# A decoder layer on one core: the first stage and the projection as one region, with the projection one block behind its queries

### Which function is being tuned?

```python
Q, K, V = split(x @ W_in.T + b_in, 3)
Q, K = rope(Q, 512), rope(K, 512)                 # the first 512 features are turned
A = sum(K / max(norm(K), 1e-12) * V, axis=tokens)  # one row of 1024 per batch
x = layernorm(x + (A * Q) @ W_out.T + b_out + x)
x = layernorm(x + causal_attention(x, ctx, ctx))   # 16 heads of 64
x = layernorm(x + ffn(x))                          # 8 experts of rank 64: W1, W2, V, U
```

### Which lines change?

The two stages become one function with one block. The split weights have one pair of buffers `w_hi, w_lo` of [P, 2, C, D] for both halves of the work. The query and output weights are split beside the context, as the expert weights were: each of the 32 tiles of the first part now handles one tile of weights (before, every second one did), and the parts go to HBM. In the last tile, each chunk of K and V weights that TensorE has finished with is overwritten by a chunk of projection weights. The projection of block n-1 runs after the queries of block n. The blocks of x use `block_hi/lo`, block 1 alone `xt_hi/lo`. Cut to its core:

```diff
+        w_hi = shared.sb("fr_w_hi", [P, 2, C, D], F32R)
+        w_lo = shared.sb("fr_w_lo", [P, 2, C, D], F32R)
...
+                def begin(t, kind):
+                    sp.wait_ge(ck_lo_ready, t * 2 + 1)
                     sp.dma_start(ck_raw, ctx_t[bass.ds(t * P, P), :]).then_inc(ck_loaded, 16)
+                    sp.wait_ge(cv_low_ready, t + 1)
+                    sp.dma_start(cv_raw.rearrange("p (e n) -> p e n", e=2),
...
+                    store_rows(t * 2, k_hi_d, k_lo_d, t)
+                    sp.wait_ge(ck_lo_ready, t * 2 + 2)
+                    sp.dma_start(raw, weight_rows(kind, t)).then_inc(ck_loaded, 16)
...
+                def end(t):
+                    store_rows(t * 2 + 1, w_hi_d, w_lo_d, t)
...
+                def load_weight(half, i, loaded):
+                    rows = slice((half * C + i) * P, (half * C + i + 1) * P)
+                    sp.dma_start(w_hi[:, half, i, :].bitcast(F32), w_hi_d[rows, :]).then_inc(loaded, 16)
+                    sp.dma_start(w_lo[:, half, i, :].bitcast(F32), w_lo_d[rows, :]).then_inc(loaded, 16)
...
+                    with sp.Fori(low, high) as pair:
+                        for u in range(2):
+                            load(pair * 2 + u, u)
+                            end(pair * 2 + u - 2)
+                            begin(pair * 2 + u - 1, kinds[u])
+                end(TILES - 2)
+                begin(TILES - 1, "u")
+                sp.wait_ge(x_lo_ready, TILES + 1)
+                load_block(0)
...
+                for i in range(C):
+                    if i == C // 2:
+                        end(TILES - 1)
+                    if i < C - 1:
+                        sp.wait_ge(w_free, i + 1)
+                    else:
+                        sp.wait_ge(k_ready, TILES)
+                    load_weight(0, i, wq_loaded[i])
+                sp.wait_ge(rot_read, TILES + 1)
+                load_angles(0)
+                sp.wait_ge(block_lo_ready, 1)
+                load_block(1)
+                for i in range(C):
...
+                    load_weight(1, i, wo_loaded)
             @block.scalar
...
+                context(TILES - 1)
+                act.wait_ge(ck_lo_ready, ROWS + 1)
+                act.wait_ge(cv_low_ready, TILES + 1)
+                split_block(0, block_hi)
                 square(TILES - 1)
...
+                queries(0)
+                act.wait_ge(v_ready, TILES + 1)
+                split_block(1, xt_hi)
...
             @block.gpsimd
...
+                def context(t):
+                    rows(t * 2)
+                    values(t)
+                    rows(t * 2 + 1)
...
+                context(TILES - 1)
+                for stored in (ck_hi_stored, ck_lo_stored):
+                    pool.wait_ge(stored, 16 * ROWS + 16)
+                split_block(0, block_hi, block_lo)
                 root(TILES - 1)
+                split_block(1, xt_hi, xt_lo)
             @block.tensor
...
+                def queries(n, hi, lo):
+                    pe.wait_ge(block_lo_ready, n + 1)
...
+                            if n is first_block and i == 0:
+                                pe.wait_ge(wq_loaded[k], 32)
...
+                tiles_but_first(last_batch)
+                pe.sem_inc(o_read, 2)
+                queries(first_block, block_hi, block_lo)
+                sum_tokens(last_batch)
+                queries(1, xt_hi, xt_lo)
+                pe.wait_ge(wo_loaded, 32 * C)
+                project(0, 0)
+                project(0, 1)
+                transpose(0)
+                with pe.Fori(2, BLOCKS) as n:
+                    queries(n, block_hi, block_lo)
+                    transpose(n * 2 - 3)
+                    project(n - 1, 0)
+                    project(n - 1, 1)
+                    transpose(n * 2 - 2)
+                transpose(TILES - 3)
+                project(BLOCKS - 1, 0)
+                project(BLOCKS - 1, 1)
+                transpose(TILES - 2)
+                transpose(TILES - 1)
             @block.vector
...
+                with dve.Fori(2, BLOCKS) as n:
+                    scaled_lo(n - 1)
+                    rotate(n // BPB, n)
+                    columns_lo(n * 2 - 3)
+                    residual_norm(n * 2 - 2)
+                    residual_norm(n * 2 - 1)
+                    columns_lo(n * 2 - 2)
+                scaled_lo(BLOCKS - 1)
```

More of the change, by code:

```diff
@@ L32 @@
 TILES = B * S // P
-ROW_TILES = 3 * TILES // 2
 TPB = S // P
@@ new lines, in stage_front @@
+        shared = Ctx(nc, sems, stage)
+        KV = 2 * D
+        N = 2 * P
+        BLOCKS = B * S // N
+        BPB = S // N
+        w_hi = shared.sb("fr_w_hi", [P, 2, C, D], F32R)
+        w_lo = shared.sb("fr_w_lo", [P, 2, C, D], F32R)
+        xt_raw = shared.sb("fr_xt_raw", [P, 2, C, P])
+        bq = shared.sb("pr_bq", [P, C])
+        a_cur = shared.sb("pr_a_cur", [P, C])
+        stats = shared.sb("pr_stats", [P, 2, 6])
+        mv, minus_half = shared.sb("pr_mv", [P, 4]), shared.sb("fr_minus_half", [P, 1])
@@ new lines, in stage_front @@
+        n2 = shared.sb("kv_n2", [P, 1])
+        rinv = shared.sb("kv_rinv", [P, 1])
+        ones = shared.sb("kv_ones", [P, 1])
+        with ExitStack() as early:
+            c = Ctx(nc, sems, early)
+            w_raw = c.sb("kv_w_raw", [P, 2, D])
+            ck_raw, cv_raw = w_raw[:, 0, :], w_raw[:, 1, :]
+            ck_hi, ck_lo = c.sb("kv_ck_hi", [P, S], F32R), c.sb("kv_ck_lo", [P, S], F32R)
+            xt_hi = c.sb("fr_xt_hi", [P, 2, C, P], F32R)
+            xt_lo = c.sb("fr_xt_lo", [P, 2, C, P], F32R)
+            bias = c.sb("kv_bias", [P, KV])
+            cs = c.sb("kv_cos_sin", [P, 2, 2, HALF])
+            rot = c.sb("kv_rot", [P, 4, HALF])
+            k_rows = c.sb("kv_k_rows", [P, D])
+            v_rows = c.sb("kv_v_rows", [P, D])
+            acc = c.sb("kv_acc", [P, D])
+            junk = c.sb("kv_junk", [P, D], BF16)
+            cv_parts = c.sb("kv_cv_parts", [P, 2 * TPB, VCOLS], BF16)
+            ps_k = c.ps("kv_ps_k", [P, D])
+            ps_v = c.ps("kv_ps_v", [P, D])
+            ps_a = c.ps("kv_ps_a", [P, C])
@@ new lines, in stage_front @@
+        c = Ctx(nc, sems, stage)
+        block_hi = c.sb("pr_xt_hi", [P, 2, C, P], F32R)
+        block_lo = c.sb("pr_xt_lo", [P, 2, C, P], F32R)
+        cols = c.sb("pr_cols", [P, 2, D], F32R)
+        rows = c.sb("pr_rows", [P, 2, D])
+        q_t = c.sb("pr_q_t", [P, C, N])
+        angles = c.sb("pr_cs", [P, 2, 2, N])
+        turned = c.sb("pr_rot", [P, 2, 2, N])
+        y_hi = c.sb("pr_y_hi", [P, C, N], F32R)
+        y_lo = c.sb("pr_y_lo", [P, C, N], F32R)
+        bo = c.sb("pr_bo", [P, D])
@@ L127, in stage_kv @@
+        cols_hi, cols_lo = cols[:, 0, :], cols[:, 1, :]
+        xr, x1_rows = rows[:, 0, :], rows[:, 1, :]
+        ps_q = c.ps("pr_ps_q", [P, C, N])
+        ps_o = c.ps("pr_ps_o", [P, D])
+        ps_t = c.ps("pr_ps_t", [P, C, P])
         w_loaded = [c.sem(f"kv_w_loaded{i}") for i in range(2)]
@@ L210, in _ @@
                 sp.wait_ge(w_lo_ready, PIECES)
[L211 to L228, removed]
[L229 to L231 removed]
+                begin(0, "q")
@@ new lines, in _ @@
+                for low, high, kinds in ((1, 4, "qq"), (4, 5, "qo"), (5, 8, "oo"), (8, 9, "o1"), (9, 12, "11"),
+                                         (12, 13, "1v"), (13, 14, "vv"), (14, 15, "vu"), (15, 16, "uu")):
+                    with sp.Fori(low, high) as pair:
[4 more added lines that the diff above has]
+                end(TILES - 2)
@@ new lines, in _ @@
+                load_angles(1)
+                sp.wait_ge(q_ready, C)
+                with sp.Fori(1, BLOCKS - 1) as n:
+                    sp.wait_ge(block_lo_ready, n + 1)
+                    load_block(n + 1)
+                    load_rows(n * 2 - 2)
+                    load_angles(n + 1)
+                    load_rows(n * 2 - 1)
+                for t in range(TILES - 4, TILES):
+                    load_rows(t)
+                for stored in (ck_hi_stored, ck_lo_stored):
+                    sp.wait_ge(stored, 16 * ROWS + 16)
@@ L257, in values, with split_block, columns, store_columns @@
                                    ACT.Copy).then_inc(cv_mid_ready, 1)
+                def context(t):
+                    rows(t * 2)
+                    values(t)
+                    rows(t * 2 + 1)
+                def split_block(n, hi):
+                    act.wait_ge(block_loaded, n * 32 + 32)
+                    if not isinstance(n, int) or n > 1:
+                        act.wait_ge(q_ready, n * (C // 2))
+                    act.activation(hi[:, :, :, :].rearrange("p j c s -> p (j c s)"),
+                                   xt_raw[:, :, :, :].rearrange("p j c s -> p (j c s)"), ACT.Copy
+                                   ).then_inc(block_hi_ready, 1)
+                def columns(t):
+                    act.wait_ge(t_ready, t + 1)
+                    act.wait_ge(cols_hi_stored, t * 16 + 16)
```

(181 more changed lines are left out.)

369 lines of the change are left out of this document (74 added, 295 removed).

### What does the profiler show before the change?

The page is one execution under the profiler, slowest core; times in us unless marked ns, Lnnn a source line. Parts: engine busy times, 40 slices in busy tenths (PEclk is TensorE's granted clock), DMA queues, the critical chain, the costliest instruction groups (busy, mean ns, idle before and its releaser), DMA issues. The chain is left out here.

```text
span 3296.4 us, 56890 instructions
## 1 busy us (share of the span) xinstructions
PE 3109.4 (94%) x18944; PEld 2580.5 (78%) x18944; DVE 1972.2 (60%) x3804; ACT 1095.4 (33%) x1697; POOL 1373.9 (42%) x685
## 2 busy tenths in 40 slices
PE   6999999994999999999599999999987999999997
PEld 4888888884888888888477777777776888888886
DVE  4555555554333333333477777777764888888887
ACT  3322222223122122122277777777761000000000
POOL 2654555451232232232277777777762222222221
PEclk9999999996999999999799999999998999999998
DMA  6665555554333333332566666666675111112111
GB/s 215 220 217 207 199 201 204 205 186 153 115 121 110 120 121 114 123 118 89 138 170 169 171 168 166 163 169 170 171 222 216 70 65 64 70 59 75 58 70 38
DMA packets 261911, 469.69 MB, mean 142 GB/s; under 512 B 84048, under 2 KB 150224, under 8 KB 261584
## 3 DMA queue, kind: packets, MB, share of 16 engines
q1 hardware_dynamic: 185632, 400.17, 39.5%
q10 hardware_dynamic: 71600, 51.91, 4.7%
q0 software_dynamic: 4608, 16.78, 1.3%
HBM read 308.75 MB, written 159.78 MB: 142 GB/s over the span
## 5 line engine op out<-in xcount | busy, mean ns | idle before, releaser
L952 POOL TENSOR_TENSOR at_w_lo<-at_w_full,at_w_hi 128x1152 f16<-128x1152 f32 x256 | 610.9, 2386 | 283.7 <-ACT at_w_hi L937 282.2
L933 ACT ACTIVATE at_w_full<-at_ps_s 128x512 f32<-128x512 f32 (+3 forms) x768 | 364.8, 486 | 251.3 <-PE at_ps_s L1012 170.8
L1034 PE MATMUL at_ps_o<-at_v_parts,at_w_hi 128*128 128x195 bf16 x2304 | 410.0, 248 | 0.0
L1032 PE MATMUL at_ps_o<-at_v_parts,at_w_lo 128*128 128x130 bf16 x2304 | 391.8, 223 | 1.4 <-POOL at_w_lo L952 1.4
L982 PE MATMUL at_ps_m<-at_k_twice,at_q_split 128*128 128x512 f32 (+2 forms) x768 | 332.6, 435 | 36.0 <-DMA at_k_twice<-k_hi_d 21.9
L1080 DVE CUSTOM_DVE_ANT_0 at_masked<-at_ps_m,at_mask_q 128x384 bf16<-128x384 f32 (+3 forms) x512 | 267.5, 523 | 129.8 <-PE at_ps_m L982 92.5
L71 PE MATMUL pr_ps_q<-pr_xt_hi,pr_w_hi 128*128 128x256 f32 x1024 | 294.3, 287 | 28.4 <-DVE pr_w_lo L718 28.4
L1427 DVE SCALAR_TENSOR_TENSOR ff_vx<-ff_h_x,ff_w 128x1024 bf16<-128x1024 f32 x256 | 315.5, 1232 | 4.5
L937 ACT ACTIVATE at_w_hi<-at_w_full 128x1152 f16<-128x1152 f32 x256 | 298.1, 1164 | 8.1
L72 PE MATMUL pr_ps_q<-pr_xt_lo,pr_w_hi 128*128 128x256 f32 x1024 | 291.7, 285 | 0.0
L73 PE MATMUL pr_ps_q<-pr_xt_hi,pr_w_lo 128*128 128x256 f32 x1024 | 291.6, 285 | 0.0
(11 more groups left out here) (153 smaller groups left out, 7347.2 us busy)
## 6 DMA issues: line engine op xcount, KB each, us to landing
at_k_twice<-k_hi_d SPq DMA_DIRECT2D x128, 256.0 KB, 5.3
v_parts_d<-kv_cv_parts SPq DMA_DIRECT2D x32, 780.0 KB, 6.7
at_v_parts<-v_parts_d SPq DMA_DIRECT2D x64, 390.0 KB, 3.1
kv_xt_raw<-in_x_t SPq DMA_DIRECT2D x32, 512.0 KB, 5.5
kv_w_raw<-in_ctx_t SPq DMA_DIRECT2D x32, 512.0 KB, 6.9
kv_w_raw<-in_ctx_v SPq DMA_DIRECT2D x32, 512.0 KB, 6.8
k_hi_d<-kv_ck_hi SPq DMA_DIRECT2D x32, 512.0 KB, 2.7
k_lo_d<-kv_ck_lo SPq DMA_DIRECT2D x32, 512.0 KB, 3.1
```

The costliest lines, as they stand in the source:

```text
L933: act.activation(w_full[:, p, at + start:at + last], ps_s[slot % 2][:, start - first:last - first], ACT.Exp, scale=DH ** -0.5).then_inc(w_ ...
L952: pool.tensor_tensor(w_lo[:, p, :], w_full[:, p, :], w_hi[:, p, :], ALU.subtract).then_inc(w_lo_ready, 1)
L1032: pe.matmul(o_tile(i, VLESS), w_lo[:, p, at:at + P], v_parts[:, u, j, 0:VLESS], start=opens, stop=False, skip_group_check=True)
L1034: mm = pe.matmul(o_tile(i, VCOLS), w_hi[:, p, at:at + P], v_parts[:, u, j, :], start=False, stop=j == min(i, TPB // 2), skip_group_check=True)
```

### What were the times without the change?

| what | value |
|---|---|
| profiled execution: its own time, its span | 3298.08 us, 3296.4 us |
| mean granted clock of TensorE | 0.976 |
| TensorE (PE) busy over the span | 3109.4 us, 94% |
| last matmul of `stage_kv`'s values / of its token sums begins | 741.15 us / 746.36 us and after |
| first matmul of `stage_proj` | 765.58 us |
| queries: one matmul after the other at granted clock 1.00, at 0.50 | 0.12 us, 0.213 us |
| K and V: one matmul after the other at granted clock 1.00 | 0.227 us |
| context to HBM: load of 512 KB in `stage_kv`, median to landing | 6.9 us |
| GpSimd: low part of a block of x (L587) / of 128x1024 rows (L308) | 4617 ns / 2779 ns |
| ScalarE: high part of a block of x (L541) / of rows (L248) | 1902 ns / 1062 ns |
| GB/s of the DMA engines while they move bytes in `stage_kv` (400 to 470 us) | mostly 281 to 431 |

### What was expected?

TensorE was taken to bound both stages, with the gain in its idle time and half clock. 33 us at the boundary plus 23 us of waits less 6 us made 50 us off 3299.6: 3250 us, range 3232 to 3277 us.

### Faster or slower?

The edit saved 1.2% of the run time.

The changed kernel takes 3263.81 us (median of 4 runs, 3260.53 to 3266.07) against 3300.51 us: the ratio is 0.9884, with a 95% interval of 0.9865 to 0.9902. That is 36.7 us off, where 50 were predicted. The profiled execution took 3260.53 us, its span is 3258.8 us, its mean granted clock 0.981 (before 0.976). PE is busy for 3111.4 us of it (before 3109.4): the gain is idle time.

The account below looks back on a forecast made before the run.

Parts of the forecast that it names:

- The boundary: Between K/V and projection parts: early split weights let queries start near 749 us; about 33 us gained.
- The waits for y: In each later block the projection no longer waits for y: 1.55 us each, 15 times, 23 us gained.
- The last block: At the end of the projection work, no queries remain to hide behind: about 6 us given back.
- The step that failed: Both stages: the change leaves TensorE's matmuls alone and acts on 64.7 us idle time and the half clock beside it.
- The strongest way to the other side: K/V part: extra weight tile through one buffer takes 24 us against 21.8; 70 us lost, 3320 us; slower given 0.07.
- the sum: Whole kernel: boundary, waits for y and last block, 33 + 23 - 6 = 50 us off 3299.6.

### Why was the prediction right, and where a step was wrong?

Main cause of the measured outcome, 36.7 us off 3300.5: TensorE lost idle time in two places. At the border of the two parts, the span from the last K/V matmul until two blocks of queries and one projection are done fell from 123.8 to 94.9 us; in 14 blocks after that the time fell from 686.4 to 654.6 us. Against it stand 21.1 us in the K and V part and 7.9 us at the end.

- **The boundary, predicted 33 us, measured 28.9.** The prediction said that weights split early and loaded over freed chunks let the queries start about 8 us after the values. They start 10.5 us after them, and run 28.6 us instead of 42.6. With everything of the change but the lag, this span is 94.8 us; with the lag alone on the old kernel it is 126.4 us. So it belongs to what the merge brought: the early weights, and the token sums moved behind the first queries, which took away a wait of 4.8 us. No run separates these two. The net miss of 4 us hides a larger one, in part made up by luck. By the prediction's own times the span was to fall from 121 us (862 less 741) to 87 us (828 less 741); it was 3 us longer before and 8 us longer after. Of the 8 us, 2.7 are a wait that was seen and sized too small: the split of block 0 on GpSimd waits for the last store of split parts, which is issued at 755.3 us behind four chunks of weights (eight loads of 512 KB) while the DMA engines are full (412 GB/s from 760 to 800 us). GpSimd in the changed kernel:

```profile
752.87 2.40 POOL L457 TENSOR_TENSOR kv_ck_lo<-kv_w_raw,kv_ck_hi 128x1024 fp32r<-128x1024 f32 x1
768.65 4.49 POOL L475 TENSOR_TENSOR pr_xt_lo<-fr_xt_raw,pr_xt_hi 128x2048 fp32r<-128x2048 f32 x1 [13.38 <-DMA w_lo_d<-kv_ck_lo]
```

  The rest is work that was reckoned at full clock and without waits: the queries of block 0 took 28.6 us where 26 were reckoned, those of block 1 24.5 for 23, the first projection 23.3 for 22. The chunks were to be in 11 us after the values, but the last wait for one ended 17.7 us after them (2.5 us of waits in all). And part of this stretch ran at half clock, as the windows of the changed kernel show (busy us of each engine, granted clock, DMA share, GB/s):

```profile
760.00:780.00 20.00, 7.72 (x35) 6.37 (x33) 3.80 (x4) 0.00 (x0) 5.00 (x2) 0.74 1.02 405
780.00:800.00 20.00, 19.64 (x155) 19.64 (x156) 0.00 (x0) 2.52 (x6) 0.00 (x0) 0.91 1.03 419
800.00:820.00 20.00, 13.98 (x104) 13.90 (x103) 11.73 (x17) 6.78 (x13) 4.89 (x1) 0.74 0.28 107
```

- **The waits for y, predicted 23 us, measured 25.5.** The gaps ahead of these 14 projections sum to 25.9 us before and 0.4 us after. With the lag alone on the old kernel the 14 blocks got 25.9 us shorter and the kernel went to 3272.5 us; with the lag taken out of the changed kernel it went back from 3263.8 to 3295.7 us. That is more than the gaps alone: in its trace nine of the 14 projections also fell to half clock, 14 us in all. The last 5.7 us in the blocks are a faster pace of the queries, 22.58 against 22.99 us for each block, which nobody predicted.
- **The last block, predicted 6 us back, measured 7.9.** A transpose there waits 6.2 us for the columns of the tile before, with no queries left to run meanwhile, and the projection behind it begins at half clock (starts 0.43 us apart, 23.6 us for the projection instead of 22.25). TensorE in the changed kernel:

```profile
1519.74 1.94 PE L591 MATMUL pr_ps_t<-ident,pr_rows 128*128 128x128 f32 x8 [6.23 <-DVE pr_cols L719]
...
1521.90 0.63 PE L71 MATMUL pr_ps_o<-fr_w_lo,pr_y_hi 128*128 128x512 f32 x1
1522.33 0.63 PE L72 MATMUL pr_ps_o<-fr_w_hi,pr_y_lo 128*128 128x512 f32 x1
```

- **The step that failed: that the change leaves the matmuls alone.** The prediction took K and V as 96 matmuls in 21.8 us per tile and feared only a stall from the extra weight tile. There was no stall: PE is busy for 200 of 200 us. But each K/V matmul came 0.2333 us after the last instead of 0.2268 us, which makes 20 us over 3072 of them, and that is more than the 13.8 us by which the time missed the prediction. The extra work beside the matmuls isn't the cause. With 224 unused bytes ahead of the operands, and all the extra work kept, the changed kernel took 3236.05 us and the pace was 0.227 us. With 32 unused bytes ahead of `xt_hi` in the old kernel, and no extra work, it took 3315.34 us and the pace was 0.2333 us. The cause is where the stationary operands `xt_hi` and `xt_lo` start: the merged function declares eight small tensors ahead of the large ones, and so moved both from a multiple of 256 bytes to 32 past one.
- **The strongest way to the other side** was that the two loads of the one context buffer take longer than a tile. They didn't: no wait of PE for them shows, and the higher traffic in that part (237 against 198 GB/s from 200 to 400 us) cost TensorE nothing: with it kept and the operands padded, the pace was 0.227 us at 241 GB/s. The Trainium skill says the same ("SBUF — State Buffer", section "Who interferes with whom": TensorE's two read ports are shared with no other engine, and DMA has ports of its own); by it the pace should not depend on traffic, and the trace agrees.
- **Not in the sum at all** were 6.4 us in attention and experts, whose code and start addresses are unchanged. They ran 1689.9 to 1703.4 us in six traces. The granted clock at their border differs between traces (0.87 before, 0.90 in the changed kernel, 0.94 with the lag alone, over 140 us); no experiment isolated this, so these 6.4 us are not shown to be an effect of the change.

So the time lay inside the range because 21 us of unpredicted loss stood against about 12 us of unpredicted gain (5.7 in the queries' pace, 6.4 behind the front); the other terms missed by 4.1, 2.5 and 1.9 us.

### What carries over to other kernels?

When stages are merged, look at where their large matmul operands start, and put small tensors behind the large ones or pad them: here 224 unused bytes took 25 to 28 us off a kernel from which the whole change had taken 37. Read the pace of matmuls start to start, because a PE that is busy for the whole of a window may still do 3% fewer of them. A lag of one block pays for the wait itself, and at times for moments of half clock that follow such a wait (after 9 of 14 gaps in one trace, 3 in another, none in a third); it gives back the fill of its last block. When something waits for a transfer that stands behind bulk loads in the queue, try it ahead of them: no run here did, and it could give at most the 10.1 us that TensorE waited here.

### What did the runs show of the hardware?

- **The start of the stationary operand sets the pace of float32 matmuls of 512 columns.** On a multiple of 256 bytes (K and V before, K and V and projection with the pad): 0.227 us. At 32 past one (K and V after, projection after, the shifted kernel) and at 64 past one (projection before): 0.233 us. The matmuls of the expert layer, of the same shape and with their stationary operand 32 past one in every kernel, ran at 0.233 us in all six traces. The moving operand started on a multiple of 256 in K, V and the projection. Other offsets weren't tried. The Trainium skill ("TensorE: Matmul & The Clock Gate", section "Back-to-back issue gap") says that in a stream of weight load and matmul pairs both set the spacing. An effect of the loaded operand's start on the spacing would fit that, but the trace doesn't show it in the loads themselves: a weight load of K and V reads 188 ns at either start.
- **In the queries it went the other way.** There the stationary weights start on a multiple of 256 in all kernels. With the moving x on one as well a block's 192 matmuls of 256 columns take 22.99 us, with it 32 bytes past one 22.58 us. With the pad they went back to 23.00 us. Of the operands of these matmuls the pad moves only x.
- **One VectorE instruction took 4.87 us instead of 0.68 us** (a product of two tensors in on-chip memory, at 805.4 us of the changed kernel) while GpSimd subtracted 128x2048 elements from 804.82 us for 4.89 us. The Trainium skill ("SBUF — State Buffer", section "Who interferes with whom") says that a VectorE instruction with two such inputs contends with a GpSimd instruction that reads there, and that the one that comes second is blocked; the trace agrees. TensorE was waiting for this same subtraction and went on to the queries of block 1, and the y that VectorE was making was ready at 816.2 us, 18 us before the projection began, so the 4 us cost it nothing. VectorE, then GpSimd, in the changed kernel:

```profile
804.67 0.68 DVE L689 TENSOR_TENSOR pr_rot<-pr_q_t,pr_cs 128x512 f32<-128x512 f32 x1
805.39 4.87 DVE L691 TENSOR_TENSOR pr_q_t<-pr_q_t,pr_cs 128x512 f32<-128x512 f32 x1
810.18 0.68 DVE L692 TENSOR_TENSOR pr_q_t<-pr_q_t,pr_cs 128x512 f32<-128x512 f32 x1
```

```profile
804.82 4.89 POOL L475 TENSOR_TENSOR fr_xt_lo<-fr_xt_raw,fr_xt_hi 128x2048 fp32r<-128x2048 f32 x1 [31.17 <-ACT fr_xt_hi L348]
```
